# Row products from split parts, and a moved score block, in a four-layer graph kernel

### What does this kernel compute?

```python
def layer(h):                                    # a convolution (three of them)
    u = einsum('bid,bjd->bij', h, h) / sqrt(D)   # row products
    delta = softmax(u, -1) * adjacency
    attn = delta / (sum(delta, -1) + 1e-10)
    ctx = (attn * upper) @ (h @ wl.T + b_l) + diag(attn) * (h @ ws.T + b_s) \
        + (attn * lower) @ (h @ wr.T + b_r)
    return relu(layernorm(ctx) * g + beta)

def second_attention(x):
    scores = einsum('bqhd,bkhd->bhqk', q, k) * scale + bias
    p = softmax(scores, -1)
    out = einsum('bhqk,bkhd->bqhd', p, v).reshape(b, n, h)
    return out @ Wo.T + bo                       # output product
```

### What was edited?

The row products of a convolution are computed from `xT_hi` and `xT_lo` in place of `hT`: for each graph high by high, then high by low and low by high, so 18 products per pair in place of 6. The high products of both graphs come first. VectorE's wait ahead of the transpose into `hT` goes, as TensorE no longer reads `hT`. In the second attention the scores of graph 1 move from behind both output products to between them.

```diff
-            def products_of_rows(ph, i, g):
-                n = 2 * (i + PAIRS * ph["k"]) + g
-                pe.wait_ge(rows_transposed, i + 1 + PAIRS * ph["p"])
-                hold(pe, dT_ready, n - 1)
-                for c in range(C):
-                    cols = hT[:, c, g * N:(g + 1) * N]
-                    last = nc.tensor.matmul(U_BANKS[g][:, 0:N], cols, cols, start=c == 0, stop=c == C - 1)
-                last.then_inc(u_in_psum, 1)
+            def products_of_rows(ph, i, s):
+
+                n = 2 * (i + PAIRS * ph["k"])
+                hi, lo = xT_hi[s], xT_lo[s]
+                for g in range(2):
+                    pe.wait_ge(xT_hi_ready, i + 1 + PAIRS * ph["p"])
+                    hold(pe, dT_ready, n + g - 1)
+                    cols = slice(g * N, (g + 1) * N)
+                    for c in range(C):
+                        nc.tensor.matmul(U_BANKS[g][:, 0:N], hi[:, c, cols], hi[:, c, cols], start=c == 0, stop=False)
+                for g in range(2):
+                    pe.wait_ge(xT_lo_ready, i + 1 + PAIRS * ph["p"])
+                    cols = slice(g * N, (g + 1) * N)
+                    for c in range(C):
+                        nc.tensor.matmul(U_BANKS[g][:, 0:N], hi[:, c, cols], lo[:, c, cols], start=False, stop=False)
+                        last = nc.tensor.matmul(U_BANKS[g][:, 0:N], lo[:, c, cols], hi[:, c, cols], start=False, stop=c == C - 1)
+                    last.then_inc(u_in_psum, 1)
...
                     if main and not is_first(i) and not ph["masked"]:
                         mix_heads(I - 1, 0)
-                        mix_heads(I - 1, 1)
                     if is_last(i):
                         pe.wait_ge(v_ready, 2 * PAIRS * (k + 1))
-                        for g in range(2):
-                            products_of_rows(PHASES[ph["p"] + 1], 0, g)
+                        products_of_rows(PHASES[ph["p"] + 1], 0, 0)
                     if main:
                         scores(I, s, 1)
+                    if main and not is_first(i) and not ph["masked"]:
+                        mix_heads(I - 1, 1)
...
                     if not (is_first(i) and before["kind"] == "attention"):
-                        products_of_rows(ph, i, 0)
-                        products_of_rows(ph, i, 1)
+                        products_of_rows(ph, i, s)
...
                 hold(dve, xT_lo_ready, J)
-                user, at = previous_rows(ph, j, 1)
-                if user and user["kind"] == "gcn":
-                    dve.wait_ge(u_in_psum, 2 * (at + 1 + PAIRS * user["k"]))
                 nc.vector.transpose(hT[:, :, :].rearrange("p c q -> p (c q)"),
```

### Where does the old version spend its time?

The page is one execution under the profiler, slowest core; times in us unless marked ns, Lnnn a source line. Parts: engine busy times, 40 slices in busy tenths (PEclk is TensorE's granted clock), DMA queues, the critical chain, the costliest instruction groups (busy, mean ns, idle before and its releaser), DMA issues. The chain is left out here.

```text
span 2479.0 us, 72034 instructions
## 1 busy us (share of the span) xinstructions
PE 2435.6 (98%) x20544; PEld 2307.5 (93%) x20544; DVE 2266.0 (91%) x8796; ACT 1673.7 (68%) x5713; POOL 821.4 (33%) x1515
## 2 busy tenths in 40 slices
PE   8999999989999999999999999999999999999998
PEld 7999999989999999999999999999999989999998
DVE  6999888889998888999999899999899989999998
ACT  6998888974444444555555588877787765565555
POOL 1121221111111111343343355555555543333333
PEclk9999999999999999999999999999999999999999
DMA  6333333334233233534434432223322224434432
GB/s 143 74 83 85 85 80 73 82 81 113 68 66 73 64 71 72 145 92 99 104 89 104 113 89 64 64 64 79 70 64 64 70 61 98 106 92 99 104 91 79
DMA packets 636300, 211.73 MB, mean 85 GB/s; under 512 B 513008, under 2 KB 636144, under 8 KB 636144
## 3 DMA queue, kind: packets, MB, share of 16 engines
q1 hardware_dynamic: 636144, 210.19, 35.4%
HBM read 147.20 MB, written 62.91 MB: 85 GB/s over the span
## 5 line engine op out<-in xcount | busy, mean ns | idle before, releaser
L772 ACT ACTIVATE prob<-score,neg_max 128x128 f32<-128x128 f32 x1536 | 595.8, 394 | 70.2 <-DVE neg_max L1058 69.9
L623 PE MATMUL bank<-w_hi,xT_hi 128*128 128x384 f32 x1728 | 598.6, 346 | 0.0
L623 PE MATMUL bank<-w_hi,xT_lo 128*128 128x384 f32 x1728 | 582.4, 337 | 0.0
L623 PE MATMUL bank<-w_lo,xT_hi 128*128 128x384 f32 x1728 | 582.0, 337 | 0.0
L623 PEld LDWEIGHTS bank<-w_lo,xT_hi 128*128 128x128 f32 x1728 | 325.7, 188 | 0.0
L623 PEld LDWEIGHTS bank<-w_hi,xT_hi 128*128 128x128 f32 x1728 | 325.4, 188 | 0.0
L623 PEld LDWEIGHTS bank<-w_hi,xT_lo 128*128 128x128 f32 x1728 | 324.7, 188 | 0.0
L772 ACT ACTIVATION_READ_ACCUMULATOR prob<-score,neg_max 128x1 f32 x1536 | 295.8, 193 | 0.0
L875 ACT ACTIVATE side_hi<-score 128x384 fp32r<-128x384 f32 x192 | 101.0, 526 | 210.7 <-DVE score L1337 210.7
L430 PE MATMUL bank<-xT_hi,w_hi 128*128 128x256 f32 x1152 | 212.6, 293 | 12.2 <-ACT w_hi L693 9.5
L492 PE MATMUL bank<-ident,prob 128*128 128x128 f32 x1536 | 204.6, 277 | 10.8 <-POOL prob L1475 5.4
(11 more groups left out here) (125 smaller groups left out, 6375.5 us busy)
## 6 DMA issues: line engine op xcount, KB each, us to landing
between<-y_out SPq DMA_DIRECT2D x256, 192.0 KB, 1.9
x_in<-between SPq DMA_DIRECT2D x512, 96.0 KB, 3.0
x_res<-between SPq DMA_DIRECT2D x96, 384.0 KB, 3.5
adj_in<-in_adj SPq DMA_DIRECT2D x160, 128.0 KB, 3.2
x_in<-in_x SPq DMA_DIRECT2D x128, 96.0 KB, 3.3
x_res<-in_x SPq DMA_DIRECT2D x32, 384.0 KB, 3.5
out_dram<-y_out SPq DMA_DIRECT2D x64, 192.0 KB, 1.9
w_raw<-in_L_gnn_Wk SPq DMA_DIRECT2D x2, 576.0 KB, 6.3
```

The lines of the kernel that those rows point to most:

```text
L623: last = nc.tensor.matmul(dst, xT[a][:, c, g * N:(g + 1) * N], w[b][:, weight, c, :], start=x == 0, stop=x == len(steps) - 1)
L772: last = nc.scalar.activation(prob[g][:, r, m, :], score[g][:, r, m, :], ACT.Exp, bias=neg_max[g][:, hd:hd + 1], scale=-1.0, accum_out=p_s ...
```

### How long did it take before?

| | |
|---|---|
| time, median of 3 | 2478.85 us (2478.54 to 2479.03) |
| the profiled execution | 2480.69 us, its span 2479.0 us |
| TensorE matmul (PE) busy | 2435.6 us, 98% |
| VectorE (DVE) busy | 2266.0 us, 91% |
| ScalarE (ACT) busy | 1673.7 us, 68% |
| GpSimd (POOL) busy | 821.4 us, 33% |
| granted TensorE clock, mean | 0.995 |
| row products (L412) | 1152 records, 144.1 us busy |
| projections of the convolutions (L623) | 5184 records, 340 ns mean |

### Did it help?

Slower: a run takes 2.4% more time than it did.

The changed kernel takes 2539.74 us (median of 4 runs, 2538.34 to 2539.92), the kernel before 2478.94 us, measured beside it. The ratio is 1.0243, 95% interval 1.0231 to 1.0256: 60.8 us slower.

What follows compares the result with a forecast made beforehand. TensorE was taken to set the pace in the convolutions, VectorE close behind, with TensorE full in the second attention. 2478.85 + 65 (row products) - 4 (attention) = 2540 us, range 2455 to 2566.

Steps and rivals of the forecast that it cites:

- The price of a product: Row products of the convolutions: each 128-column fp32r product costs 0.105 to 0.117 us, set by the weight load.
- Whether it stands on the path: Convolutions: what the row products gain or lose appears almost whole in each of the 96 pairs.
- that term: Row products of the convolutions: 1.9 to 2.1 us per pair against 1.26, so 60 to 81 us more over 96 pairs.
- No new wait for the low parts: Convolutions: the low parts' subtraction, from 1003.86 for 0.96 us, ends before the row products start, so no new wait.
- The attention's term: Second attention: scores of the second graph come about 1.6 us earlier; 0 to 8 us off 32 pairs, 4 in the sum.
- the products' term: Row products of the convolutions: their added time over 96 pairs, entered in the sum as 65 us.
- The way to the other side: Row products: columns alone set the price, 1.05 us against 1.26 per pair, kernel at 2455 us; chance of faster 0.29.
- The third way: Row products: each costs a whole fp32 product, 0.21 us; 2.5 us more per pair, about 2720 us; no chance given.

### Why was the prediction right?

**The main cause.** The split row products need 18 loads of a 128x128 stationary block per pair where the fp32 products needed 12, and at 128 streamed columns TensorE goes at the pace of those loads, 0.112 us each. Six more are 0.67 us a pair and 64 us over 96 pairs; the kernel lost 60.8, from 2478.94 to 2539.74 us. Two runs of one execution each show that it is the load: with 14 of the 18 products streaming 64 columns in place of 128 they still started 0.11 us apart (2534.61 us), and with a stationary block of 64 columns in place of 128 they started 0.06 us apart (2472.64 us). A third shows that nothing else in the change counts for more than about 3 us: with the low by high products left out, so 12 in place of 18, and all else as changed, the kernel took 2478.91 us, the time of before.

**The price of a product.** The prediction put it at 0.105 to 0.117 us, bounded by what a 128-wide fp32 record and a 256-column fp32r product cost. It measured 0.112. The Trainium skill, "TensorE: Matmul & The Clock Gate", section "LDWEIGHTS (loading the stationary operand)", has the load time go by the columns of the block, as columns / 1.2 ns, which gives as an estimate 107 ns for 128 and 53 for 64. The traces agree in kind and nearly in size where the distance from load to load is taken: 112 ns, and 60 ns or less for 64, where the 128 streamed columns (0.058 us at the price of the wider products) are as long themselves. The load records themselves last longer, 0.19 and 0.14 us, and overlap. The same page, section "Back-to-back issue gap", states about 81 ns for a product of 128 columns in a stream of loads and products; here the measurement decides, and it is 112 ns.

**Whether it stands on the path.** The prediction said that the row products' gain or loss shows almost whole in each of 96 pairs, as TensorE sets the pace and VectorE's row maximum waits for them. It did: the start of VectorE's transpose, once a step, repeats every 13.33 us before and 13.98 us after in the first convolution, every 13.47 and 14.16 in a stretch of the second, 13.36 and 13.98 in the third. That is 0.62 to 0.69 us, of 0.67 that the six products cost. VectorE's growing wait (8.3 to 63.9 us) is the same time and not a second loss. One thing that the prediction read from a single step is rare: the 0.70 us for which TensorE waited there for a copy by VectorE. Over the kernel before, TensorE was idle for 2.8 us at that product (the third figure; the two ahead of it are busy time and mean length):
```profile
L641 PE MATMUL bank<-score,dT 128*128 128x384 f32 x192 | 79.8, 497 | 2.8 <-DVE score L1337 1.9
```
So TensorE sets the pace nearly everywhere in the convolutions: in a stretch of 380 us of the second it was busy for 378.4.

**The size of that term** was a little high: 0.68 us a pair taken, 65 us in all, against the 57.5 us by which the convolutions grew between the two traces (0.60 a pair on average, 0.62 to 0.69 in the steps just named; what took back the difference is not shown). The 12 records before had been read as 1.26 us, to the first projection product (1006.20 us). The next one starts 0.25 us behind it, where its peers need 0.18, so part of the last load shows there; with it the records cost 1.33 us, 0.111 each. Before and after, a load costs the same.

**No new wait for the low parts.** Forecast and borne out: in the step shown they are complete 0.7 us before their first use, and the kernel with 12 of the 18 products, which keeps both waits, lost nothing (2478.91 us).

**The attention's term** missed: 4 us were taken off for moving the scores of the second graph ahead of an output product, and nothing that the runs can show came of it. In the trace that layer takes 597.0 us before and 596.6 after, and the kernel before with this move alone took 2478.12 us, a ratio of 0.9998 (0.9989 to 1.0007). The prediction had written that TensorE is full there and still granted it small waits; VectorE takes the scores in its own order, in the step looked at about 0.8 us after they are ready.

**The closeness of the total** is in part luck. 65 - 4 = 61 us meets the measured 60.8 because two small misses cancel: the products' term was some 4 us above the measured loss, and the attention's 4 us did not exist.

**The way to the other side** was that streamed columns alone set the price (0.058 us a product, 2455 us). A product of 128 columns came down to about that price only where its stationary block was 64 columns wide (0.06 us). The third way, 0.21 us a product as for a whole fp32 one, did not occur: it was 0.112.

### What carries over to other kernels?

Count stationary loads, not passes or columns, when a matmul streams as few columns as its block is wide and the block fills all 128 rows. At 128 by 128 two fp32 records beat three fp32r products, 1.33 to 2.0 us per pair here. At 384 streamed columns it is the other way: the two records of an fp32 context product take 0.65 to 0.72 us to the start of the next fp32 product (1003.57, 1004.29 and 1004.94 us before the change), three fp32r projections 3 x 0.176 = 0.53. And look at how full an engine is before reordering its work: where TensorE was busy for 397 of 400 us, the new order bought nothing measurable.

### What did the runs show of the hardware?

- In this kernel, fp32r products with a 128x128 block start 0.112 us apart for 64 and for 128 streamed columns, 0.117 for 256 (projections of the second attention) and 0.176 for 384 (projections of the convolutions). So up to 256 columns cost hardly more than 64: the row products have room, by estimate, for twice the columns at nearly the same price. No run here used that room.
- Products of equal arithmetic, 128x64 by 128 against 128x128 by 64, differ by a factor of nearly two in time, 0.06 against 0.11 us. Which operand is made the narrow one matters.
- An fp32 product is two records, each with a load of its own, and at 128 columns each costs what one fp32r product costs (0.111 and 0.112 us).
- The 0.112 us are for blocks that fill all 128 rows. The scores of the attentions have blocks of 32 rows and 128 columns, and 24 of their products with 24 loads take 0.88 us (1756.04 to 1756.91 in the changed kernel), 0.04 each.
